# A four-layer graph network on one core: the order of the pieces on five engines and the PSUM banks, set anew

## The chip, the core and the metric

The kernel runs on one core of one Trainium2 chip. The metric is the device time of one execution in microseconds (us), as the median of several runs. The core has a matmul engine (PE, whose weight loads stand apart as PEld), a vector engine (DVE), a scalar engine (ACT), a general engine (POOL) and a queue engine (SP) that issues the transfers (DMAs). Each of them runs its own instructions strictly in order, and they meet through semaphores.

## What is computed

128 graphs of 128 nodes with 256 features go through four layers, each with a layer norm and a ReLU ahead of it and a residual sum behind it. Cut to what matters:

```python
h = jnp.maximum(_layernorm(x), 0.0); x = x + gat0(h, adj)        # 128 features of attention, 128 of h @ W
h = jnp.maximum(_layernorm(x), 0.0); x = x + message(h, adj)     # deg * (h @ Wi + b) + adj @ (h @ Wj)
h = jnp.maximum(_layernorm(x), 0.0); x = x + attention(h, adj)   # 8 heads of 32, masked softmax, Wo
h = jnp.maximum(_layernorm(x), 0.0); x = x + gat3(h, adj)        # single-head attention with leaky ReLU
```

## The kernel before

The 128 graphs are taken as 64 groups of two. All work on a group is cut into some 130 **pieces**, each a small function such as `cast_query(g)`, which waits for the semaphores it needs and issues its instructions. Every engine has a list called `slot`. The program walks `t` over the groups and, for each `t`, goes once through the list: `at(4, cast_query)` means that slot `t` runs `cast_query` on group `t - 4`. So a slot holds one piece of every kind, for groups that stand at different depths, and once the pipeline is full each engine does in a slot what one group costs. The numbers in `at` matter only relative to the others on the same engine; between the engines nothing but the semaphores sets the order.

Every operand of a matmul is kept as an fp16 high part and an fp16 low part and goes through the PE in transposed form. The transposition is done by DMA: `move0` to `move3` turn the normalised rows `h_rows` into `h_t` for the four layers (two halves of the slot's work), `move_heads_hi` and `move_heads_lo` turn the attention probabilities, and `move_out` turns the mixed heads (`mix_t`). With the load of `x` (`load_x`) and the store (`store_x`) the SP issues nine transfers in a slot, in a fixed order on one queue.

The stretch around the change, with the lines of the profile:

- ACT: `cast_query` (L1030) and `cast_key` (L1033) read what the PE's `make_query` and `make_key` left in PSUM. `keep_feat3_0` (L1095) and `keep_feat3_1` (L1099) keep the features of layer 3, `expo0` (L992, L995) is the softmax of layer 0, `norm0_1` (L973) and `norm0_0` (L964) normalise a new group, and `leaky3` (L1106, L1102) and `keep_probs0` (L1001) follow.
- POOL: `rows_hi0` (L1185) waits for `norm0`; behind it stand `rows_lo0` (L1189), three small pieces, `rows_hi2` and `rows_lo2` (L1245, L1249), which release `move2`, and then `rows_hi3` and `rows_lo3` (L1268, L1272), which release `move3`.
- SP: `move2` (L356), `store_x` (L376, waits for the last update of `x` on the DVE, L895), `load_x` (L315), `move3` (L372), `move_out` (L368, waits for `split_out_0` on the DVE, L864), `move1`, the two head transfers, `move0` (L342).
- PE: `make_value`, `feat0`, `make_key` (L523, waits for `move2`), `logit_rows0`, `make_query` (L508), `feat3_0` (waits for `move3`), `feat3_1`, `project_0` (waits for `move_out`), `project_1`, `turn_probs0_0`, `logit_rows3` (L410, L412), `turn_probs0_1`, `head_scores`. All triples of matmuls are issued from one helper (L403 to L405).

Eight PSUM banks hold all results of the PE. A table gives each kind of result its bank, and a piece that writes a bank waits until the last reader of it is through, for example

```python
def make_key(g):
    ...
    pe.wait_ge(move2_done[g % 2], 16 * (g // 2) + 16)
    if g >= 1:
        pe.wait_ge(split_head_3_done, g)      # key and scores of head 3 share bank 2
```

For group 0 alone some pieces carry the preparation of the weights with them: `norm0_0(0)` also makes the high part of two weights and waits for the load of `w_i`, the last weight that is loaded ahead of the loop.

Of the kernel before, what the change touches and what calls it, by code (L numbers as in the profile page):

```python
# [8 lines left out]
ALU = mybir.AluOpType  # L9
# [3 lines left out]
P = 128  # L13
# [8 lines left out]
FOLD = [0, 1, 2, 5]  # L22
# [10 lines left out]
PARTS = 7  # L33
# [9 lines left out]
def build(nc, x_in, adj, adj_t, w0, w0_t, a0, w_i, w_j, b1, w_q, w_k, b_qk, w_v, b_v, w_o, b_o, w3, w3_t, a3, out):  # L43
# [7 lines left out]
    with ctx:  # L51
# [102 lines left out]
        r0_ps = ps[4]  # L154
        p0_ps = ps[1]
        s0_ps = ps[3]
        mj_ps = ps[1]
# [3 lines left out]
        k_ps = ps[2]  # L161
        v_ps = ps[0]
        sc0_ps = ps[5]
        sc1_ps = ps[6]
        sc2_ps = ps[7]
# [3 lines left out]
        pr_ps = ps[4]  # L169
        f30_ps = ps[3]  # L170
        f31_ps = ps[7]
        r3_ps = ps[3]
        p3_ps = ps[0]
        s3_ps = ps[0]
        sc_ps = [sc0_ps, sc1_ps, sc2_ps, sc3_ps]

# [11 lines left out]


# [6 lines left out]
        norm0_0_done = sem("norm0_0_done")  # L196
# [4 lines left out]
        keep_feat0_done = sem("keep_feat0_done")  # L201
        logit_rows0_done = sem("logit_rows0_done")
        leaky0_0_done = sem("leaky0_0_done")
# [9 lines left out]
        add_feat0_done = sem("add_feat0_done")  # L213
        stats1_1_done = sem("stats1_1_done")
# [5 lines left out]
        relu_hi1_done = sem("relu_hi1_done")  # L220
        relu_lo1_done = sem("relu_lo1_done")
        move1_done = [sem(f"move1_done_{k}") for k in range(2)]
        message_source_done = sem("message_source_done")
        message_own_done = sem("message_own_done")
        keep_message_done = sem("keep_message_done")
        split_message_done = sem("split_message_done")
        gather_done = sem("gather_done")
        update1_own_done = sem("update1_own_done")
        update1_done = sem("update1_done")
        stats2_1_done = sem("stats2_1_done")  # L230
        mean_var2_done = sem("mean_var2_done")
        add_eps2_done = sem("add_eps2_done")
        power2_done = sem("power2_done")
# [5 lines left out]
        make_query_done = sem("make_query_done")  # L239
        make_value_done = sem("make_value_done")  # L240
# [7 lines left out]
        head_exp_0_done = sem("head_exp_0_done")  # L248
        head_max_1_done = sem("head_max_1_done")
        head_exp_1_done = sem("head_exp_1_done")  # L250
        head_exp_2_done = sem("head_exp_2_done")
        head_max_3_done = sem("head_max_3_done")
        head_exp_3_done = sem("head_exp_3_done")
        keep_head_0_done = sem("keep_head_0_done")
        keep_head_1_done = sem("keep_head_1_done")
        split_head_1_done = sem("split_head_1_done")
        keep_head_2_done = sem("keep_head_2_done")
        split_head_2_done = sem("split_head_2_done")
        keep_head_3_done = sem("keep_head_3_done")
# [5 lines left out]
        head_norm_0_done = sem("head_norm_0_done")  # L265
        head_sum_1_done = sem("head_sum_1_done")
        invert_heads_1_done = sem("invert_heads_1_done")
        head_norm_1_done = sem("head_norm_1_done")
        keep_out_0_done = sem("keep_out_0_done")
        split_out_0_done = sem("split_out_0_done")  # L270
# [5 lines left out]
        stats3_1_done = sem("stats3_1_done")  # L276
# [8 lines left out]
        feat3_0_done = sem("feat3_0_done")  # L285
        feat3_1_done = sem("feat3_1_done")
        keep_feat3_1_done = sem("keep_feat3_1_done")
        logit_rows3_done = sem("logit_rows3_done")
        leaky3_0_done = sem("leaky3_0_done")
# [3 lines left out]
        inv_sum3_done = sem("inv_sum3_done")  # L293
        turn_probs3_1_done = sem("turn_probs3_1_done")
        keep_probs3_done = sem("keep_probs3_done")
        gat_sum3_done = sem("gat_sum3_done")
        update3_0_done = sem("update3_0_done")
# [12 lines left out]
        def _(sp):  # L310
# [39 lines left out]
            def move1(g):  # L350
                sp.wait_ge(relu_lo1_done, g + 1)
                sp.dma_start(h1_t[g % 2][:, :, :], h1_rows[g % 2][:, :, :, :].rearrange("p h b d -> p (h b d)"), transpose=True).then_inc(move1_done[g % 2], 16)
# [21 lines left out]
            def store_x(g):  # L374
                sp.wait_ge(update3_0_done, g + 1)
                sp.dma_start(out_groups[g], x[g % XBUF][:, :, :]).then_inc(x_moved[g % XBUF], 16)  # L376

            def slot(at):
                at(0, load_x)
                at(7, move3)  # L380
                at(6, move_out)
                at(2, move1)
                at(5, move_heads_hi)
                at(5, move_heads_lo)
                at(0, move0)
                at(3, move2)
                at(7, store_x)
# [6 lines left out]
        def _(pe):  # L394
            def turn(bank, src, b):

                for c in range(KC):
                    last = pe.transpose(bank[:, (c * GROUP + b) * P:(c * GROUP + b + 1) * P], src[:, b, c * P:(c + 1) * P], ident[:, :])
                return last

# [35 lines left out]
            def feat0(g):  # L436
# [3 lines left out]
                if g >= 1:  # L440
                    pe.wait_ge(update0_1_done, g)
# [8 lines left out]
            def logit_rows0(g):  # L450
# [3 lines left out]
                if g >= 5:  # L454
                    pe.wait_ge(split_out_0_done, g - 4)
# [18 lines left out]
            def message_source(g):  # L474
                if g == 0:
                    pe.wait_ge(w_split, W_TURN.index("j") + 1)
                pe.wait_ge(move1_done[g % 2], 16 * (g // 2) + 16)
                for b in range(GROUP):
# [5 lines left out]
            def message_own(g):  # L484
                if g == 0:
                    pe.wait_ge(w_split, W_TURN.index("i") + 1)
                if g >= 4:
                    pe.wait_ge(update2_done, g - 3)
# [6 lines left out]
            def gather(g):  # L495
                pe.wait_ge(split_message_done, g + 1)
                pe.matmul(ag_ps[:, :], agg[:, :], mj_hi[g % 2][:, :], start=True, stop=False)
                last = pe.matmul(ag_ps[:, :], agg[:, :], mj_lo[g % 2][:, :], start=False, stop=True)
                last.then_inc(gather_done, 1)

            def make_query(g):
                if g == 0:
                    pe.wait_ge(bias_ready, 3)
                    pe.wait_ge(w_split, W_TURN.index("q") + 1)
                if g >= 2:
                    pe.wait_ge(split_out_1_done, g - 1)
                for e in range(KC):
                    pe.matmul(q_ps[:, e * GROUP * P:(e + 1) * GROUP * P], qk_bias[:, (0 + e) * P:(1 + e) * P], unit_rows[:, 0:GROUP * P],  # L508
# [7 lines left out]
            def make_key(g):  # L516
                if g == 0:
                    pe.wait_ge(w_split, W_TURN.index("k") + 1)
# [814 lines left out]
```

## Time and profile before

| | us |
|---|---|
| median of 3 runs | 1143.55 |
| lowest, highest | 1142.82, 1147.37 |
| the profiled execution: span from first to last instruction | 1144.0 |
| busy ACT, PE, DVE, POOL | 1056.3, 1054.0, 1043.0, 949.6 |
| between `cast_query` of slot 7 and of slot 64 (57 slots) | 943.71 |
| ahead of it, behind it | 103.44, 96.85 |

The profiled execution has no time of its own beside its span, which lies 0.45 us above the median of the runs, so the two are used as one. Three engines are busy over 91% of the span. An average over the span says little here, since the start and the end are latency and the middle is one slot repeated, so the middle is read slot by slot: the distance between two starts of one line is the length of a slot, and whatever makes a slot longer than the shortest ones is a wait.

### The profile page before, as it was taken

Reading aid. Unit: us, or ns where it says so; the run is one execution under the profiler, and the core shown is the slowest. Engines: PE = TensorE matmul, PEld = TensorE weight load, DVE = VectorE, ACT = ScalarE, POOL = GpSimd, SP = SyncE. Lnnn points to the kernel's source line nnn. Section 1 sums busy time; section 2 is a strip of 40 time slices with the busy share of each in tenths; the row PEclk is TensorE's granted clock in tenths of the full one; section 3 lists DMA queues with packets and bytes.
Section 4 is the critical chain, followed back from the end, with each engine's and each line's share of the span. In section 5 each row is a group of like instructions: output and inputs, shape, how many; then the busy total and the mean of one; then the engine's idle time right before and its main releaser. Section 6 shows DMA issues by size and latency. Waiting matters only on the chain.

```text
span 1144.0 us, 38802 instructions
## 1 busy us (share of the span) xinstructions
PE 1054.0 (92%) x14872; PEld 883.0 (77%) x14872; DVE 1043.0 (91%) x2911; ACT 1056.3 (92%) x3145; POOL 949.6 (83%) x1734
## 2 busy tenths in 40 slices
PE   4689999999999999999999999999999999999964
PEld 3467888788878878887887888888888888888752
DVE  4489999999999999999999999999999999999961
ACT  3489999999999999999999999999999999999862
POOL 3888899889989989988898988889888988998521
PEclk9899999999999999999999999999999999999997
DMA  5369999999999999999999999999999999999872
GB/s 149 68 110 167 180 177 182 167 187 171 181 176 178 171 169 182 180 179 168 182 167 179 183 178 173 169 189 171 174 176 183 170 168 190 180 174 156 151 139 51
DMA packets 643514, 190.05 MB, mean 166 GB/s; under 512 B 607232, under 2 KB 643328, under 8 KB 643328
## 3 DMA queue, kind: packets, MB, share of 16 engines
q1 hardware_dynamic: 642560, 187.24, 94.9%
q8 instruction: 117, 1.92, 0.7%
q14 instruction: 69, 0.57, 0.2%
q10 hardware_dynamic: 768, 0.33, 0.1%
HBM read 19.73 MB, written 16.78 MB: 32 GB/s over the span
## 4 chain that ended last, share of the span: by engine, by line
ACT 47%; DMA 16%; POOL 14%; PE 12%; DVE 9%; issue 3%; POOLq 0%; SPq 0%; DVEq 0%
DMA h_t<-h_rows 11%; PE ps L403 3%; DMA mix_t<-mix_rows 3%; PE ps L405 3%; PE ps L404 3%; ACT ps L1053 3%; ACT ps L1042 3%; ACT ps L1048 3%; ACT ps L1059 3%; POOL h_rows L1189 3%; POOL h_rows L1249 2%; ACT relu L973 2%; ACT relu L964 2%; ACT query_hi L1030 2%; ACT key_hi L1033 2%
## 5 line engine op out<-in xcount | busy, mean ns | idle before, releaser
L403 PE MATMUL ps<-w_hi,h_t 128*128 128x256 f16 (+2 forms) x1280 | 330.5, 265 | 31.4 <-DMA h_t<-h_rows 28.3
L404 PE MATMUL ps<-w_lo,h_t 128*128 128x256 f16 (+2 forms) x1280 | 329.5, 264 | 0.0
L405 PE MATMUL ps<-w_hi,h_t 128*128 128x256 f16 (+2 forms) x1280 | 326.4, 264 | 0.0
L403 PEld LDWEIGHTS ps<-w_hi,h_t 128*128 128x128 f16 x1280 | 125.3, 98 | 53.7 <-DMA h_t<-h_rows 33.0
L403 PE MATMUL ps<-h_t,w_hi 128*128 128x256 f16 x512 | 139.6, 273 | 0.0
L405 PE MATMUL ps<-h_t,w_lo 128*128 128x256 f16 x512 | 139.6, 273 | 0.0
L404 PE MATMUL ps<-h_t,w_hi 128*128 128x256 f16 x512 | 139.6, 273 | 0.0
L405 PEld LDWEIGHTS ps<-w_hi,h_t 128*128 128x128 f16 x1280 | 125.6, 98 | 14.3
L404 PEld LDWEIGHTS ps<-w_lo,h_t 128*128 128x128 f16 x1280 | 126.3, 99 | 13.2
L1185 POOL TENSOR_SCALAR h_rows<-relu 128x512 f16<-128x512 f32 x64 | 39.5, 618 | 64.3 <-ACT relu L964 64.3
L403 PEld LDWEIGHTS ps<-v_hi,head_t_hi 128*128 128x128 f16 x1024 | 79.9, 96 | 8.8 <-issue 2.3
L404 PEld LDWEIGHTS ps<-v_lo,head_t_hi 128*128 128x128 f16 x1024 | 78.7, 96 | 6.9 <-issue 0.3
L403 PE MATMUL ps<-v_hi,head_t_hi 128*128 128x33 f16 x1024 | 84.0, 178 | 0.0
L405 PE MATMUL ps<-v_hi,head_t_lo 128*128 128x33 f16 x1024 | 83.9, 177 | 0.0
L404 PE MATMUL ps<-v_lo,head_t_hi 128*128 128x33 f16 x1024 | 83.9, 177 | 0.0
L1048 ACT ACTIVATE ps<-ps,head_nmax 128x128 f32<-128x128 f32 x256 | 82.6, 527 | 0.0
L1221 POOL TENSOR_TENSOR x<-x,deg_b 128x512 f32<-128x512 f32 x64 | 81.6, 1275 | 0.0
L1241 POOL TENSOR_TENSOR x<-x,out_bias 128x512 f32<-128x512 f32 x64 | 81.3, 1270 | 0.0
L1053 ACT ACTIVATE ps<-ps,head_nmax 128x128 f32<-128x128 f32 x256 | 79.8, 484 | 0.0
L405 PEld LDWEIGHTS ps<-v_hi,head_t_lo 128*128 128x128 f16 x1024 | 78.6, 96 | 0.0
L1189 POOL TENSOR_TENSOR h_rows<-relu,h_rows 128x512 f16<-128x512 f32 x64 | 74.0, 1156 | 5.4
L1216 POOL TENSOR_TENSOR h_rows<-relu,h_rows 128x512 f16<-128x512 f32 x64 | 74.0, 1156 | 5.3
(181 smaller groups left out, 4622.4 us busy)
## 6 DMA issues: line engine op xcount, KB each, us to landing
x<-in_x SPq DMA_DIRECT2D x64, 256.0 KB, 3.9
out<-x SPq DMA_DIRECT2D x64, 256.0 KB, 2.7
h_t<-h_rows SPq DMA_TRANSPOSE x256, 3.6
head_t_hi<-head_hi SPq DMA_TRANSPOSE x64, 4.7
head_t_lo<-head_lo SPq DMA_TRANSPOSE x64, 6.2
mix_t<-mix_rows SPq DMA_TRANSPOSE x64, 3.4
w_f<-in_w_o SPq DMA_DIRECT2D x1, 256.0 KB, 4.1
w3t_f<-in_w_t SPq DMA_DIRECT2D x1, 256.0 KB, 3.8
```

What stands on the lines that cost most here:

```text
L403: pe.matmul(o, lh, rh, start=start, stop=False)
L404: pe.matmul(o, lh, rl, start=False, stop=False)
L405: return pe.matmul(o, ll, rh, start=False, stop=stop)
L1042: last = act.activation(sc0_ps[:, j * P:(j + 1) * P], sc0_ps[:, j * P:(j + 1) * P], ACT.Exp, bias=head_nmax[g % 2][:, 0, j:j + 1])
L1048: last = act.activation(sc1_ps[:, j * P:(j + 1) * P], sc1_ps[:, j * P:(j + 1) * P], ACT.Exp, bias=head_nmax[g % 2][:, 1, j:j + 1])
L1053: last = act.activation(sc2_ps[:, j * P:(j + 1) * P], sc2_ps[:, j * P:(j + 1) * P], ACT.Exp, bias=head_nmax[g % 2][:, 2, j:j + 1])
L1059: last = act.activation(sc3_ps[:, j * P:(j + 1) * P], sc3_ps[:, j * P:(j + 1) * P], ACT.Exp, bias=head_nmax[g % 2][:, 3, j:j + 1])
L1185: pool.tensor_scalar(h0_rows[g % 2][:, 0, :, :], relu0[g % 2][:, :, :], 1.0, 0.0, ALU.mult, ALU.add).then_inc(rows_hi0_done, 1)
L1189: pool.tensor_tensor(h0_rows[g % 2][:, 1, :, :], relu0[g % 2][:, :, :], h0_rows[g % 2][:, 0, :, :], ALU.subtract).then_inc(rows_lo0_done, 1)
L1216: pool.tensor_tensor(h1_rows[g % 2][:, 1, :, :], relu1[g % 2][:, :, :], h1_rows[g % 2][:, 0, :, :], ALU.subtract).then_inc(relu_lo1_done, 1)
L1221: pool.tensor_tensor(x[g % XBUF][:, :, :], x[g % XBUF][:, :, :], deg_b1[:, :].unsqueeze(1).to_broadcast([P, GROUP, D]), ALU.add)
L1241: pool.tensor_tensor(x[g % XBUF][:, :, :], x[g % XBUF][:, :, :], out_bias[:, :].unsqueeze(1).to_broadcast([P, GROUP, D]), ALU.add)
```

## The change

No operation is added, dropped or resized. On PE, DVE, ACT and POOL the list of pieces stands in another order, the banks are dealt out anew, and the waits and signals follow the new neighbours (a signal moves to whichever of two pieces comes last; a wait moves to whichever comes first).

```diff
-        r0_ps = ps[4]
+        r0_ps = ps[3]
-        mj_ps = ps[1]
+        mj_ps = ps[3]
-        k_ps = ps[2]
+        k_ps = ps[5]
-        pr_ps = ps[4]
-        f30_ps = ps[3]
-        f31_ps = ps[7]
+        pr_ps = ps[3]
+        f30_ps = ps[2]
+        f31_ps = ps[4]
...
             def norm0_0(g):
-                act.activation(relu0[g % 2][:, 0, :], x[g % XBUF][:, 0, :], ACT.Relu, bias=nshift0[g % 2][:, 0:1], scale=rstd0[g % 2][:, 0:1]).then_inc(norm0_0_done, 1)
+                act.wait_ge(shift0_done, g + 1)
+                act.activation(relu0[g % 2][:, 0, :], x[g % XBUF][:, 0, :], ACT.Relu, bias=nshift0[g % 2][:, 0:1], scale=rstd0[g % 2][:, 0:1])
                 if g == 0:
                     act.wait_ge(w0_ready, 1)
                     act.activation(w0_hi[:, :, :], w0_f[:, :, :], ACT.Copy, scale=WEIGHT_SCALE).then_inc(w0_hi_made, 1)
-                if g == 0:
                     hi_part("i", COL_WI, D)
...
             def slot(at):
                 at(0, load_x)
-                at(7, move3)
-                at(6, move_out)
...
-                at(7, store_x)
+                at(8, move3)
+                at(7, move_out)
...
+                at(9, store_x)
```

On the SP the nine transfers keep their order. With every other transfer shifted by one, `load_x` (still 0) fetches a group one slot earlier than before relative to the rest, and `store_x` (7 to 9) stores one slot later. On the PE `make_query` now stands ahead of `make_key` and waits for `move2`, `feat0` stands ahead of `make_value`, `feat3_1` ahead of `feat3_0`, and `turn_probs0_1` ahead of `logit_rows3`. On the DVE `stats0_1` moves back by about one slot, `split_value` goes ahead of `row_max0`, and `split_head_3` goes behind `split_out_0`. On POOL `add_deg_bias` moves from behind `rows_lo1` to a place ahead of `shift2`, and `add_out_bias` to a place behind `rows_lo1`.

ACT in the full pipeline, from `leaky0_0` to `keep_probs0` (`query_hi` is `cast_query`, `key_hi` is `cast_key`, `g_0` with 258 columns is `keep_feat3`, `prob_0` is `expo0`, `relu_1` is `norm0`). Before:

```order
L982 ACTIVATE leaky_0<-ps,g_0 128x128
L1030 ACTIVATE query_hi<-ps 128x512
L1033 ACTIVATE key_hi<-ps 128x512
L1095 ACTIVATE g_0<-ps 128x258
L1099 ACTIVATE g_0<-ps 128x258
L992 ACTIVATE prob_0<-leaky_0,nmax_0 128x128
L995 ACTIVATE prob_0<-leaky_0,nmax_0 128x128
L973 ACTIVATE relu_1<-x,nshift_1,rstd_1 128x256
L964 ACTIVATE relu_1<-x,nshift_1,rstd_1 128x256
L1106 ACTIVATE leaky_0<-ps,g_0 128x128
L1102 ACTIVATE leaky_0<-ps,g_0 128x128
L1001 ACTIVATE prob_t_0<-ps 128x256
```

The same stretch of ACT in the changed kernel, from `cast_query` to `leaky3_0`:

```order
L1022 ACTIVATE query_hi<-ps 128x512
L975 ACTIVATE leaky_0<-ps,g_0 128x128
L980 ACTIVATE leaky_0<-ps,g_0 128x128
L958 ACTIVATE relu_1<-x,nshift_1,rstd_1 128x256
L1026 ACTIVATE key_hi<-ps 128x512
L1089 ACTIVATE g_0<-ps 128x258
L984 ACTIVATE prob_0<-leaky_0,nmax_0 128x128
L987 ACTIVATE prob_0<-leaky_0,nmax_0 128x128
L1085 ACTIVATE g_0<-ps 128x258
L965 ACTIVATE relu_1<-x,nshift_1,rstd_1 128x256
L993 ACTIVATE prob_t_0<-ps 128x256
L1093 ACTIVATE leaky_0<-ps,g_0 128x128
```

One of the two `norm0` pieces now stands ahead of `cast_key`, the two `expo0` stand between the two `keep_feat3`, and both `leaky0` stand behind `cast_query`.

ACT at the start of the program, group 0 (`relu_0` is `norm0`, `w_hi` the weights, the second of them with the wait for `w_i`). Before:

```order
L973 ACTIVATE relu_0<-x,nshift_0,rstd_0 128x256
L964 ACTIVATE relu_0<-x,nshift_0,rstd_0 128x256
L967 ACTIVATE w_hi<-w_f 128x260
L960 ACTIVATE w_hi<-w_f 128x2x256
L977 ACTIVATE g_0<-ps 128x2x130
```

The same place in the changed kernel:

```order
L958 ACTIVATE relu_0<-x,nshift_0,rstd_0 128x256
L961 ACTIVATE w_hi<-w_f 128x260
L953 ACTIVATE w_hi<-w_f 128x2x256
L965 ACTIVATE relu_0<-x,nshift_0,rstd_0 128x256
L969 ACTIVATE g_0<-ps 128x2x130
```

The second half of the first `norm0`, which POOL's `rows_hi0` waits for, now stands behind the two weights.

DVE in the full pipeline, from the last update of `x` to `split_out_0` (`head_lo` is a `split_head`, `head_inv` and `ps<-ps,head_inv` are the normalisation of the heads, `mix_rows` is `split_out`). Before:

```order
L895 SCALAR_TENSOR_TENSOR x<-ps,inv_1,x 128x256
L842 TENSOR_TENSOR head_lo<-ps,head_hi 128x512
L855 RECIPROCAL head_inv<-ps 128x8
L786 TENSOR_TENSOR x<-ps,x 128x512
L846 RECIPROCAL head_inv<-ps 128x8
L859 TENSOR_TENSOR ps<-ps,head_inv 128x8x32
L850 TENSOR_TENSOR ps<-ps,head_inv 128x8x32
L819 TENSOR_REDUCE head_nmax<-ps 128x4
L868 TENSOR_TENSOR mix_rows<-ps,mix_rows 128x256
L864 TENSOR_TENSOR mix_rows<-ps,mix_rows 128x256
```

The same stretch of the DVE in the changed kernel:

```order
L890 SCALAR_TENSOR_TENSOR x<-ps,inv_1,x 128x256
L780 TENSOR_TENSOR x<-ps,x 128x512
L852 RECIPROCAL head_inv<-ps 128x8
L894 SCALAR_TENSOR_TENSOR x<-ps,inv_1,x 128x256
L839 RECIPROCAL head_inv<-ps 128x8
L856 TENSOR_TENSOR ps<-ps,head_inv 128x8x32
L843 TENSOR_TENSOR ps<-ps,head_inv 128x8x32
L816 TENSOR_REDUCE head_nmax<-ps 128x4
L861 TENSOR_TENSOR mix_rows<-ps,mix_rows 128x256
L848 TENSOR_TENSOR mix_rows<-ps,mix_rows 128x256
```

`split_head_3` has left this stretch (it follows two pieces later), and `update1` (`x<-ps,x`) stands ahead of the last update of layer 3.

## Rows read from the trace of the kernel before

**Rows 1.** The page: busy us (share) by engine; queue of instruction loads: packets, MB.

```profile
PE 1054.0 (92%) x14872; PEld 883.0 (77%) x14872; DVE 1043.0 (91%) x2911; ACT 1056.3 (92%) x3145; POOL 949.6 (83%) x1734
...
q8 instruction: 117, 1.92, 0.7%
```

**Rows 2.** Timeline of ACT, `cast_query` of four slots: start, duration, instruction, idle time.

```profile
103.44 0.76 ACT L1030 ACTIVATE query_hi<-ps 128x512 f16<-128x512 f32 x1
...
367.95 0.81 ACT L1030 ACTIVATE query_hi<-ps 128x512 f16<-128x512 f32 x1
...
384.00 0.99 ACT L1030 ACTIVATE query_hi<-ps 128x512 f16<-128x512 f32 x1
...
1047.15 0.82 ACT L1030 ACTIVATE query_hi<-ps 128x512 f16<-128x512 f32 x1
```

**Rows 3.** Waits in 103.4 to 1047.2, PE, DVE, POOL: us, times, longest.

```profile
PE ps L403 <- DMA h_t<-h_rows: 11.9, 13, 1.3
PE ps L523 <- DMA h_t<-h_rows: 10.7, 17, 0.9
PE ps L403 <- DMA mix_t<-mix_rows: 4.6, 9, 0.7
...
DVE stats L723 <- DMA x<-in_x: 6.1, 16, 1.0
...
POOL h_rows L1185 <- ACT relu L964: 56.5, 57, 1.8
```

**Rows 4.** Timeline of one long slot: ACT, SP, PE.

```profile
534.29 0.60 ACT L1030 ACTIVATE query_hi<-ps 128x512 f16<-128x512 f32 x1 [0.41 <-PE ps L405]
...
536.97 0.59 ACT L964 ACTIVATE relu<-x,nshift,rstd 128x256 f32<-128x256 f32 x1
...
542.60 1.24 SPq L356 DMA_TRANSPOSE h_t<-h_rows  x1
...
547.51 0.28 PE L523 MATMUL ps<-unit_rows,qk_bias 128*128 128x256 f16 x1 [0.83 <-DMA h_t<-h_rows]
...
551.11 0.60 ACT L1030 ACTIVATE query_hi<-ps 128x512 f16<-128x512 f32 x1 [0.41 <-PE ps L405]
...
553.87 0.27 PE L412 MATMUL ps<-mask,ident_b 128*128 128x256 bf16 x1
```

**Rows 5.** DMA views of 542:544, 576:577.5 (`move2`), 412.5:414 (`move3`): us to landing.

```profile
h_t<-h_rows SPq DMA_TRANSPOSE x1, 4.9
...
h_t<-h_rows SPq DMA_TRANSPOSE x1, 3.1
...
h_t<-h_rows SPq DMA_TRANSPOSE x1, 5.4
```

**Rows 6.** DMA view of 436 to 439: GB/s in 40 slices; instruction packets.

```profile
GB/s 195 232 191 208 195 218 433 191 225 171 167 82 27 0 0 0 0 0 7 7 7 10 7 10 10 10 10 7 14 143 287 294 283 290 300 283 290 294 290 276
...
q8 instruction: 1, 0.02, 2.0%
```

**Rows 7.** Timeline of ACT in a slot in which `move3` was late.

```profile
319.39 0.39 ACT L1095 ACTIVATE g<-ps 128x258 f32<-128x258 f32 x1 [0.38 <-PE ps L405]
320.05 0.39 ACT L1099 ACTIVATE g<-ps 128x258 f32<-128x258 f32 x1 [0.27 <-PE ps L405]
```

**Rows 8.** Timeline of DVE at `split_head_3`; waits of SP in 103.4 to 1047.2 for `move_out`.

```profile
527.20 0.68 DVE L842 TENSOR_TENSOR head_lo<-ps,head_hi 128x512 f16<-128x512 f32 x1
527.80 0.20 DVE L855 RECIPROCAL head_inv<-ps 128x8 f32<-128x8 f32 x1
...
SPq L368 <- DVE mix_rows L864: 26.6, 46, 1.1
```

**Rows 9.** Timeline of ACT at the start: `norm0_0` of group 0, `w_i`, `norm0_0` of group 1.

```profile
7.31 0.58 ACT L964 ACTIVATE relu<-x,nshift,rstd 128x256 f32<-128x256 f32 x1
...
13.23 0.63 ACT L960 ACTIVATE w_hi<-w_f 128x512 f16<-128x512 f32 x1 [3.91 <-DMA w_f<-in_w_i]
...
19.99 0.58 ACT L964 ACTIVATE relu<-x,nshift,rstd 128x256 f32<-128x256 f32 x1
```

More of the change, by code:

```diff
@@ L32 @@
 XBUF = 11
-PARTS = 7
+PARTS = 9
 COL_W3 = 0
@@ L394, in _ @@
         def _(pe):
[L395 to L399, printed above, removed]
             def triple(o, lh, ll, rh, rl, start, stop):
@@ L633, in slot @@
             def slot(at):
-                at(7, gat_sum3)
-                at(2, gather)
-                at(5, head_sum_1)
-                at(5, head_sum_0)
-                at(4, make_value)
-                at(0, feat0)
-                at(3, make_key)
-                at(0, logit_rows0)
-                at(3, make_query)
-                at(6, feat3_0)
-                at(6, feat3_1)
-                at(5, project_0)
-                at(5, project_1)
-                at(0, turn_probs0_0)
-                at(6, logit_rows3)
-                at(0, turn_probs0_1)
-                at(3, head_scores)
-                at(0, gat_sum0)
-                at(1, message_source)
-                at(6, turn_probs3_0)
-                at(6, turn_probs3_1)
-                at(1, message_own)
+                at(8, turn_probs3_0)
+                at(8, turn_probs3_1)
+                at(3, message_own)
+                at(8, gat_sum3)
+                at(3, gather)
+                at(6, head_sum_1)
+                at(6, head_sum_0)
+                at(1, feat0)
+                at(5, make_value)
+                at(4, make_query)
+                at(1, logit_rows0)
+                at(4, make_key)
+                at(7, feat3_1)
+                at(7, feat3_0)
+                at(6, project_0)
+                at(6, project_1)
+                at(1, turn_probs0_0)
+                at(1, turn_probs0_1)
+                at(7, logit_rows3)
+                at(4, head_scores)
+                at(1, gat_sum0)
+                at(2, message_source)
             run(slot)
@@ L941, in slot @@
-                at(2, split_message)
-                at(7, inv_sum3)
-                at(2, update1_own)
-                at(7, update3_1)
-                at(7, update3_0)
+                at(8, invert_heads_0)
+                at(8, head_norm_1)
+                at(8, head_norm_0)
+                at(7, head_max_1)
+                at(8, split_out_1)
+                at(8, split_out_0)
+                at(2, stats0_0)
+                at(7, split_head_2)
+                at(7, split_head_3)
@@ new lines, in slot @@
+                at(8, mean_var3)
+                at(6, head_max_3)
+                at(3, inv_sum0)
+                at(6, head_max_0)
+                at(3, update0_1)
+                at(3, update0_0)
+                at(3, stats1_1)
+                at(3, stats1_0)
+                at(9, inv_sum3)
+                at(3, mean_var1)
+                at(6, head_max_2)
+                at(4, split_message)
+                at(4, update1_own)
+                at(9, update3_0)
+                at(4, update1)
@@ L1121, in slot @@
             def slot(at):
+                at(3, norm1_0)
+                at(7, keep_out_1)
+                at(7, keep_out_0)
+                at(6, keep_head_2)
+                at(6, keep_head_3)
+                at(2, keep_feat0)
+                at(6, head_exp_1)
+                at(6, keep_head_0)
+                at(6, keep_head_1)
+                at(6, keep_value)
+                at(5, cast_query)
+                at(2, leaky0_0)
+                at(2, leaky0_1)
+                at(1, norm0_0)
+                at(5, cast_key)
+                at(8, keep_feat3_1)
+                at(2, expo0_0)
+                at(2, expo0_1)
+                at(8, keep_feat3_0)
+                at(1, norm0_1)
+                at(2, keep_probs0)
+                at(8, leaky3_0)
+                at(8, leaky3_1)
+                at(4, norm2_0)
+                at(4, norm2_1)
+                at(8, expo3_0)
+                at(8, expo3_1)
+                at(5, head_exp_3)
+                at(3, keep_message)
+                at(8, keep_probs3)
+                at(7, norm3_1)
                 at(7, norm3_0)
-                at(5, keep_head_3)
                 at(5, head_exp_0)
```

356 lines of the change are left out of this document (152 added, 204 removed).

## The prediction

> **What bounds the kernel now.** I read the busy times first. ACT, PE and DVE are each busy over 91% of the span [rows 1], so no single engine stands out and a new order can win only what waits cost. I then took the lengths of the slots, from the starts of one ACT line. From slot 7 to slot 64 there are 57 slots in 943.71 us, 16.56 us each, while the shortest, two of which stand side by side in the rows, take 16.05 us [rows 2]. In those ACT never waits, so 16.05 us is what ACT's own work costs and the least that any order of the same pieces can reach. The excess is 943.71 - 57 x 16.05 = 28.9 us. That is all that the middle of the program has to give, 2.5% of the time.
>
> Where it goes stands in the view of waits over the same stretch. The PE waits 11.9 us for `h_t` at L403 (nearly all of it `move3` at `feat3_0`), 10.7 us for `move2` at `make_key` and 4.6 us for `move_out` at `project_0`, together 27.2 us in 39 waits [rows 3]. That is almost the excess, so the slots are long because transposed operands land late. The DVE's 6.1 us for `x` come beside it [rows 3].
>
> Why they land late: a `move2` with nothing in its way takes 3.1 us, others 4.9, and a `move3` has taken 5.4 [rows 5]. In the stretch of 436 to 439 us the transfers fall from about 200 GB/s to between 0 and 10 for some 16 of 40 slices, 1.2 us, and one packet of instructions is loaded in that stretch [rows 6]. There are 117 such packets [rows 1], about 1.7 in a slot of 16.56 us, and they drift through the slot. So a transfer is late by about 1.2 us every few slots, whichever one the pause meets. The Trainium skill, page "Runtime: NRT & Kernel Launch", section "Instruction fetch mechanics", says that instructions come in blocks of 16 KiB and that the cost of crossing a block is mostly hidden. The trace agrees on the block (1.92 MB in 117 packets) and not on the cost to other transfers: they stand still for over 1 us.
>
> Why a late `move2` costs a slot: it closes a loop of one slot. In the long slot of the rows `cast_query` starts at 534.29, `norm0_0` ends at 536.97 + 0.59 = 537.56 (3.27), POOL's four row pieces lead to the issue of `move2` at 542.60 (5.04), it lands 4.9 later, `make_key` starts at 547.51, and `cast_query` at 551.11 (3.60) [rows 4]. The loop is 3.27 + 5.04 + 3.60 = 11.9 us and the landing: 15.0 with 3.1, 16.8 with 4.9. The first leaves 1.0 us to spare beside 16.05; the second is the slot that was measured. A pause of 1.2 us doesn't fit, and while lateness repeats, every slot pays.
>
> **The change part by part.** All operations stay, so I charge only moved waits, against the profiled span of 1144.0 us, which is 0.45 above the median.
>
> *`move2`.* `make_query` now comes first, and on ACT only `cast_key`, one `keep_feat3`, two `expo0`, the other `keep_feat3` and one `norm0` lie between the PE's second product and the end of `norm0`, since one `norm0` went ahead of `cast_key`. Against before that removes one cast and one `norm0` of about 0.5 us each: 3.27 becomes about 2.2. The loop is then 2.2 + 5.04 + 3.60 = 10.8 and the landing: 15.7 us with 4.9, under 16.05. What is late next is ACT's `leaky3`. It needs `logit_rows3`, which ended at 553.87 + 0.27 = 554.14, 6.63 us after `make_key` started [rows 4], and now has one transpose of 0.1 ahead of it. It stands behind `norm0`, so its wait reaches the next `move2` only through the rest of ACT's slot, some 15.9 us. This loop spans two slots: 6.8 + 15.9 + 5.0 = 27.7 and the landing; half of it is 16.3 us with 4.9. So a repeated late `move2` costs about 0.25 a slot instead of 0.75, while a single one after clean slots still stops the PE as before. Of 10.7 us I take 5 as gained; the bounds are 0 and 10.7.
>
> *`move3`.* Its place on SP and PE stays. In a late slot ACT waited 0.38 at the first and 0.27 at the second `keep_feat3` [rows 7], and both delayed `norm0`, POOL, and so the next slot's transfers. Now two `expo0` lie between them, which hide the second wait, and half of `norm0` has already run. The first late one in a row costs what it did, the next ones less. Of 11.9 us I take 4; bounds 0 and 11.9.
>
> *`move_out`.* It waits for `split_out_0` 46 times, 26.6 us [rows 8]. `split_head_3` has left the stretch ahead of it, 527.80 - 527.20 = 0.60 us of DVE time [rows 8], and `keep_head_3` the same stretch on ACT. The PE's longest wait for it is 0.7 [rows 3], so nearly all goes: 4 of 4.6 us; bounds 0 and 4.6. `split_head_3` and `keep_head_3` are covered where they went, since the head transfers wait for the pieces of head 1, still last. If that cover fails, the 0.6 comes back in the head transfers.
>
> *`x`.* The load is a slot earlier, so the 16 waits of 6.1 us go [rows 3]. DVE has less work than ACT: their busy times differ by 1056.3 - 1043.0 = 13.3 us [rows 1], about 0.2 a slot, and that already hid much of a mean wait of 6.1 / 16 = 0.38. I take 2; bounds 0 and 6.1. The store, now a slot late, waits for nothing, and SP reaches `load_x` sooner.
>
> *Neutral.* POOL's moved biases stand beside an idle of 56.5 us in 57 slots at `rows_hi0` [rows 3], 1.0 us each, enough for the 0.2 to 0.7 us that `rows_hi1` may now wait for `norm1_0`. The banks put `feat0`, ahead of `make_value` now, close behind `update1` on the DVE; by my count of the pieces it is just ready in time. Price if not: 0.1 to 0.3 a slot, as far as the PE has no slack. I take 0 and keep it for the range.
>
> *The start.* For group 0 the second half of `norm0` now stands behind the weights. It ended at 7.31 + 0.58 = 7.89; it will start behind the row at 13.23, which waited for `w_i`, so at about 13.75, and end at 14.33: 6.4 us later [rows 9]. All that follows hangs on it: `rows_hi0(0)`, `move0(0)`, the loads behind that on SP, `feat0(0)`, and `norm0` of group 1 (19.99 before [rows 9]). Nothing hides it. In the first slots, with engines part empty, the one-slot loop sets the pace and is 1.1 shorter; over about three of them I take back half of that, 1.5. So +5; bounds +3 and +6.4. The end of the program is one group's latency in the same order: 0.
>
> Sum: 1144.0 - 5 - 4 - 4 - 2 + 5 = **1134.0 us**, 0.8% faster. Bounds: 1144.0 - 28.9 + 3 = 1118 and 1144.0 + 6.4 = 1150.
>
> **The rivals.** *The gain is spent.* Lateness comes singly, a stopped PE is a loss wherever ACT's pieces stand, and only `move_out` and `x` pay: 1144.0 - 6 + 5 to 6.4, about 1144. For it: the places of `make_*`, `feat3` and `project` on the PE are as before, so the slack of a single transfer there hardly grows. Against it: the long slots of the trace stand in rows of three.
>
> *All is absorbed.* Every slot takes 16.05: 1144.0 - 28.9 + 5 = 1120. For it: the freed queue lets the head transfers start about 0.5 earlier, and there is less to wait behind. Against it: a PE that stops loses, and it has little to spare.
>
> *Slower: the store meets `move2`.* `store_x` no longer waits and `load_x` follows, so 512 KB always start inside the flight of `move2`. If that makes 5.5 of its landing in every slot, as the `move3` right behind a load took 5.4 [rows 5], the two-slot loop is (27.7 + 5.5) / 2 = 16.6, 0.04 over today, and the start adds 5: 1144.0 + 57 x 0.04 + 5 = 1151. It decides from a landing of 5.4 on. Against it: `move2` took 3.1 with a store issued 1.5 us behind it.
>
> *No lateness to absorb.* By the rule cited above, fetches are hidden, the late landings would be something that the order does not touch, and only the start would show: 1144.0 + 5 = 1149. The skill's page is "Runtime: NRT & Kernel Launch"; the pause in the rows speaks against it.
>
> **How the numbers follow.** Forecast (1126 to 1138) 0.52; gain spent 0.22; all absorbed 0.14; slower 0.08; no lateness 0.04. About 0.5%, 5.7 us, is what a measurement of this kernel tells from no change. Faster is 0.52 + 0.14 = 0.66, same 0.22 + 0.04 = 0.26, slower 0.08. The range of 8 in 10 goes from 1120, half of the absorbed case, to 1147, most of the spent one.
>
> **What would show it.** In the profile after: slots of 16.2 to 16.4 on average from `cast_query` to `cast_query`; PE waits for `move_out` and DVE waits for `x` near 0; waits for `move2` about half; long slots no longer in threes; the first `keep_feat0` and `move0(0)` some 5 to 6 us later. I am wrong if the PE's waits keep their 27 us, if a new wait of PE on DVE at `feat0` appears in most slots, if `move2` lands in over 5 us as a rule, or if the start is no later.

## The result, and the profile after

The changed kernel takes 1141.61 us, median of 20 runs (1139.83 to 1144.18), beside 1143.83 us (1140.67 to 1148.87) for the kernel before in 20 runs. The ratio is 0.9977, with a 95% interval of 0.9966 to 0.9988: faster by 0.2%, 2.2 us. The forecast was 1134.0, 0.8% faster, inside a range of 1120 to 1147. So the sign and the range held, and most of the gain did not come.

First the busy times and the instruction loads of the changed kernel, on the page (answering [rows 1]).

```profile
PE 1061.3 (93%) x14872; PEld 880.4 (77%) x14872; DVE 1045.9 (92%) x2911; ACT 1054.5 (93%) x3145; POOL 952.8 (84%) x1734
...
q8 instruction: 118, 1.93, 0.7%
```

No more and no less work, as the change says. The place of the gain and of the loss shows only by stages. The stages are cut at the starts of `cast_query`: up to its fourth one (the start), the 57 slots behind it (the middle), and the rest (the end). Here is the view of busy times by stretch, first of before, then of after; its columns are the stretch, its length, the busy time of PE, PEld, DVE, ACT and POOL with counts, the granted PE clock, the DMA share and GB/s.

```profile
0.00:103.44 103.44, 70.58 (x746) 55.43 (x747) 68.04 (x195) 62.82 (x163) 71.46 (x131) 0.95 0.60 117
103.44:1047.15 943.71, 914.21 (x13227) 774.54 (x13225) 913.72 (x2562) 931.02 (x2795) 843.66 (x1542) 1.00 1.03 176
1047.15:1143.97 96.82, 69.18 (x904) 53.02 (x902) 61.28 (x156) 62.46 (x192) 34.52 (x63) 0.90 0.66 118
```

```profile
0.00:106.16 106.16, 68.09 (x741) 53.61 (x742) 67.59 (x193) 62.70 (x160) 69.61 (x131) 0.97 0.55 117
106.16:1036.61 930.45, 917.96 (x13226) 770.60 (x13224) 916.36 (x2563) 928.05 (x2795) 845.51 (x1537) 1.00 1.04 178
1036.61:1139.77 103.16, 75.20 (x910) 56.17 (x908) 62.00 (x159) 63.75 (x193) 37.65 (x67) 0.83 0.64 115
```

The start is 2.7 us longer, the middle 13.3 shorter, the end 6.3 longer. The prediction had +5, -15 and 0. Its middle was nearly right and its end was wrong.

The waits in the middle of the changed kernel (answering [rows 3]; us, times, longest), PE and then DVE:

```profile
PE ps L496 <- DMA h_t<-h_rows: 5.9, 14, 0.9
PE ps L394 <- DMA h_t<-h_rows: 2.8, 8, 0.6
PE ps L394 <- DMA mix_t<-mix_rows: 2.4, 7, 0.7
```

```profile
DVE x L865 <- PE ps L396: 10.6, 29, 0.8
DVE head_lo L813 <- ACT head_hi L1038: 0.3, 1, 0.3
```

`move2` (L496 is `make_query`) fell from 10.7 to 5.9, `move3` from 11.9 to 2.8, `move_out` from 4.6 to 2.4, and the DVE's wait for `x` is gone. The transfers themselves are not faster: in slots 9 to 58 `move3` lands in 4.19 us on average before and after. It is the order that bears their lateness better.

### The profile page after: what moved, and what is told of

Same layout as the page of the kernel before. It is cut to its first block, busy times and chain, and to the rows that moved or that the text cites. A ratio compares the mean times of both kernels' runs of the same rounds, so it can differ in the third digit from the quotient of the medians.

```text
span 1139.8 us, 38857 instructions
## 1 busy us (share of the span) xinstructions
PE 1061.3 (93%) x14872; PEld 880.4 (77%) x14872; DVE 1045.9 (92%) x2911; ACT 1054.5 (93%) x3145; POOL 952.8 (84%) x1734
## 4 chain that ended last, share of the span: by engine, by line
ACT 56%; PE 13%; DMA 10%; DVE 9%; POOL 9%; issue 2%; SPq 1%; POOLq 0%; DVEq 0%
DMA h_t<-h_rows 6%; PE ps L394 4%; ACT ps L1063 4%; ACT ps L1053 3%; ACT ps L1035 3%; ACT ps L1043 3%; DMA mix_t<-mix_rows 3%; PE ps L396 3%; PE ps L395 3%; ACT relu L1004 2%; ACT relu L958 2%; ACT key_hi L1026 2%; ACT head_hi L1038 2%; ACT relu L965 2%; ACT mj_hi L1008 2%; ACT relu L998 2%
## 5 line engine op out<-in xcount | busy, mean ns | idle before, releaser
L1043 ACT ACTIVATE ps<-ps,head_nmax 128x128 f32<-128x128 f32 x256 | 79.5, 480 | 0.0
L394 PE MATMUL ps<-w_hi,mix_t 128*128 128x256 f16 x256 | 70.4, 275 | 6.6 <-DMA mix_t<-mix_rows 5.7
L1053 ACT ACTIVATE ps<-ps,head_nmax 128x128 f32<-128x128 f32 x256 | 75.6, 417 | 0.0
```

The source lines that it names most:

```text
L394: pe.matmul(o, lh, rh, start=start, stop=False)
L1043: last = act.activation(sc1_ps[:, j * P:(j + 1) * P], sc1_ps[:, j * P:(j + 1) * P], ACT.Exp, bias=head_nmax[g % 2][:, 1, j:j + 1])
L1053: last = act.activation(sc2_ps[:, j * P:(j + 1) * P], sc2_ps[:, j * P:(j + 1) * P], ACT.Exp, bias=head_nmax[g % 2][:, 2, j:j + 1])
```

## The experiments

All times are medians; the ratio is to the kernel before, run on the same chip in turn. The kernel before had medians of 1143.8, 1142.6, 1141.6 and 1143.1 in the four rounds (after; a_start, a_floor, a_store and b_sp; b_expo, b_norm0, a_start_ph128 and a_start_ph64; the last four rows), so kernels of different rounds are compared by their ratios. The stages come from the one profiled execution of each kernel, cut as above (us), whose time lies up to 2.4 us from the median of its kernel.

| kernel | start | middle | end | time | ratio (95%) |
|---|---|---|---|---|---|
| before | 103.4 | 943.7 | 96.8 | 1143.8 | 1 |
| after | 106.2 | 930.5 | 103.2 | 1141.6 | 0.9977 (0.9966 to 0.9988) |
| a_start | 101.3 | 930.0 | 102.7 | 1135.6 | 0.9947 (0.9929 to 0.9966) |
| a_floor | 107.5 | 930.2 | 101.3 | 1141.9 | 0.9998 (0.9985 to 1.0011) |
| a_store | 106.5 | 942.2 | 103.0 | 1155.4 | 1.0121 (1.0095 to 1.0146) |
| b_sp | 103.7 | 937.3 | 98.7 | 1141.7 | 1.0000 (0.9985 to 1.0014) |
| b_expo | 104.9 | 937.9 | 98.1 | 1140.5 | 0.9988 (0.9978 to 0.9997) |
| b_norm0 | 110.2 | 965.1 | 99.6 | 1176.3 | 1.0307 (1.0286 to 1.0328) |
| a_start_ph128 | 106.6 | 930.5 | 100.5 | 1138.6 | 0.9977 (0.9965 to 0.9989) |
| a_start_ph64 | 102.8 | 929.3 | 98.4 | 1134.6 | 0.9939 (0.9924 to 0.9954) |
| a_start_s64 | 103.1 | 928.3 | 99.5 | 1133.6 | 0.9921 (0.9900 to 0.9941) |
| a_start_s32 | 100.9 | 931.7 | 101.0 | 1135.4 | 0.9934 (0.9913 to 0.9956) |
| b_s64 | 103.9 | 942.0 | 101.0 | 1146.5 | 1.0038 (1.0022 to 1.0053) |
| b_s96 | 103.5 | 939.3 | 104.7 | 1148.1 | 1.0041 (1.0027 to 1.0056) |

**The start (a_start).** The weights of group 0 go back behind both halves of `norm0`.

```diff
             def norm0_0(g):
...
-                if g == 0:
-                    act.wait_ge(w0_ready, 1)
-                    act.activation(w0_hi[:, :, :], w0_f[:, :, :], ACT.Copy, scale=WEIGHT_SCALE).then_inc(w0_hi_made, 1)
-                    hi_part("i", COL_WI, D)
             def norm0_1(g):
...
+                if g == 0:
+                    act.wait_ge(w0_ready, 1)
+                    act.activation(w0_hi[:, :, :], w0_f[:, :, :], ACT.Copy, scale=WEIGHT_SCALE).then_inc(w0_hi_made, 1)
+                    hi_part("i", COL_WI, D)
```

> The changed kernel with the two weights of group 0 moved behind norm0_1(0), as before the change. Theory (the late start goes straight through): move0(0) is issued at 9.9 again instead of 16.3, the third cast_query comes 2 to 3 us earlier than at 90.4, the start of the middle at 103.5 instead of 106.2, and the whole time falls by 2 to 3 us. Rival (the pipeline takes the delay back until it is full, or it is lost elsewhere): the time stays within 1 us.

The ACT timeline at the start, changed kernel first (L953 waits for `w_i`, L965 is the second half of `norm0`), then a_start (L961 is that half):

```profile
13.09 0.63 ACT L953 ACTIVATE w_hi<-w_f 128x512 f16<-128x512 f32 x1 [3.67 <-DMA w_f<-in_w_i]
13.63 0.59 ACT L965 ACTIVATE relu<-x,nshift,rstd 128x256 f32<-128x256 f32 x1
```

```profile
7.24 0.58 ACT L961 ACTIVATE relu<-x,nshift,rstd 128x256 f32<-128x256 f32 x1
```

The delay is 13.63 - 7.24 = 6.4 us, as predicted, and 106.2 - 101.3 = 4.8 of it reach the middle. The span falls by 5.7 (1139.77 to 1134.07). Of the time the two ratios give 0.3%, 3.4 us, with intervals that touch; the medians, 6.0 apart, are of different rounds. Expected were 2 to 3, since only 2.7 had been seen as lost at the start. Against before the start is now 2.1 shorter: the other part of the new order saves something while the pipeline fills. How much is not sure, since with the code shifted, below, the same order starts in 100.9 to 103.1 (a_start, a_start_s64, a_start_s32) and that of before in 103.4 to 103.9.

**A wait inside ACT's own slot (a_floor).** The clean slots of the changed kernel take 16.21 to 16.23, not 16.05. ACT in one of them, where L1085 is `keep_feat3_0`, L965 `norm0_1`, L993 `keep_probs0` and L1093 `leaky3_0`; then the PE's `logit_rows3` (L401, L403), which needs the first and which the last needs:

```profile
304.69 0.62 ACT L1085 ACTIVATE g<-ps 128x258 f32<-128x258 f32 x1
304.96 0.84 ACT L965 ACTIVATE relu<-x,nshift,rstd 128x256 f32<-128x256 f32 x1
305.46 0.62 ACT L993 ACTIVATE prob_t<-ps 128x256 f32<-128x256 f32 x1
305.95 0.39 ACT L1093 ACTIVATE leaky<-ps,g 128x128 f32<-128x128 f32 x1
...
309.70 0.43 ACT L1107 ACTIVATE prob_t<-ps 128x256 f32<-128x256 f32 x1
309.96 0.65 ACT L1081 ACTIVATE relu<-x,nshift,rstd 128x256 f32<-128x256 f32 x1
```

```profile
305.37 0.43 PE L401 MATMUL ps<-ident,g 128*128 128x128 f32 x2
305.64 0.27 PE L403 MATMUL ps<-mask,ident_b 128*128 128x256 bf16 x1
```

`keep_feat3_0` ends at 305.31, the PE starts at 305.37 and ends at 305.64 + 0.27 = 305.91, `leaky3_0` starts at 305.95. A keep of this shape otherwise lets the next piece start 0.26 later (309.70 to 309.96), here 0.49. So ACT loses 0.23 us in such a slot, and no view of waits lists it, since `keep_probs0`, which ends at 305.46 + 0.62 = 306.08, overlaps it.

```diff
-                at(1, norm0_0)
                 at(5, cast_key)
...
                 at(8, keep_feat3_0)
+                at(1, norm0_0)
                 at(1, norm0_1)
                 at(2, keep_probs0)
```

> The changed kernel with one ACT piece moved: norm0_0 stands directly ahead of norm0_1, no longer ahead of cast_key. In the changed kernel the clean slots take 16.21 us, not 16.05. Theory (a wait inside ACT's own slot): ACT keeps the second half of the features of layer 3, the PE turns it in logit_rows3, and leaky3 waits for that with only norm0_1 and keep_probs0 to do meanwhile, 0.23 us too few in every slot. With norm0_0 as a third piece there the clean slots fall to 16.0 to 16.1, the middle (57 slots) from 930.5 to between 921 and 926, the time by 5 to 9 us. Rival (the PE is at its own work of 16.2 in a slot): clean slots stay at 16.21 and the time stays within 2 us. Second rival (the gain of the change came from norm0_0 ahead of cast_key): waits of the PE for move2 grow again and the middle gets longer than 930.

The clean slots fell to 16.09 to 16.12, and the middle did not move (930.2 for 930.5). Nor did the time fall: the ratio is 0.9998, for 0.9977 of the changed kernel. A clean slot of after and one of a_floor, by the starts of `cast_query`:

```profile
301.88 0.81 ACT L1022 ACTIVATE query_hi<-ps 128x512 f16<-128x512 f32 x1
...
318.11 0.81 ACT L1022 ACTIVATE query_hi<-ps 128x512 f16<-128x512 f32 x1
```

```profile
418.05 0.79 ACT L1022 ACTIVATE query_hi<-ps 128x512 f16<-128x512 f32 x1
...
434.15 0.88 ACT L1022 ACTIVATE query_hi<-ps 128x512 f16<-128x512 f32 x1
```

What the clean slots won (57 x 0.11 = 6.3) the others lost: the middle lies 930.5 - 57 x 16.21 = 6.5 over its clean slots in after and 930.2 - 57 x 16.10 = 12.5 in a_floor. The PE's waits for transposes grew beside it, from 11.1 to 13.0 us, for `move2` from 5.9 to this:

```profile
PE ps L496 <- DMA h_t<-h_rows: 7.1, 18, 0.8
```

So the wait inside the slot is real, and the expected gain of 5 to 9 us did not come. Two readings are left. A late transfer may have cost that time anyway; or a_floor gave back what the change had won by `norm0_0` ahead of `cast_key`, which was its second rival. No run has the one without the other, and which loop sets the common 16.32 is not settled.

**SP alone (b_sp), and the store put back (a_store).** The first puts only the SP list of the change into the kernel before; the second takes one number of it back.

```diff
-                at(7, move3)
-                at(6, move_out)
...
+                at(8, move3)
+                at(7, move_out)
...
+                at(9, store_x)
```

```diff
-                at(9, store_x)
+                at(8, store_x)
```

> The kernel before with the SP order of the change alone: load_x a slot earlier and store_x a slot later than the rest. By the prediction the 6.1 us in which the DVE waits for x go and the time falls by 2 us (bounds 0 and 6). The rival that the store, which now waits for nothing, starts inside the flight of move2 would make slots 0.04 longer, 2 us in all. In the last slots the store now follows move_out: 1 to 2 us longer there.

> The changed kernel with store_x back in its old slot (8 instead of 9), so that the store no longer follows the move_out and move3 of the last groups. Theory (the store meets the last transposes): the last move_out lands in 3.2 instead of 4.8 and the stretch behind the last cast_query falls from 56.6 to about 55; the clock of 0.71 there and the order of the heads keep the rest of the 3.9 us that it grew by. Rival (the end is long for its clock and its order alone): the stretch stays at 56 to 57. In the middle SP waits again for the update in each slot: between 0 and 0.1 us a slot, 0 to +6 us.

In b_sp the DVE's wait for `x` is gone and the PE's for `move3` falls from 11.9 to 7.7, since SP stands less at the store ahead of `load_x` and `move3` (10.1 us in the middle, for 21.2). The profiled middle is 6.4 shorter, the end 1.9 longer, and the time the same within 0.15%, where 2 us less were expected. In a_store the waits of SP in the middle show why the change needs its late store (L373 is `store_x`):

```profile
SPq L373 <- DVE x L894: 82.4, 57, 1.7
SPq L353 <- POOL h_rows L1237: 69.5, 55, 2.0
```

With the new DVE order the last update ends later, SP would stand 1.4 us at the store in every slot, and `move3` behind it would be late: the PE's waits for it grow from 2.8 to 11.6 us and the middle by 11.8, where 0 to 6 was expected. The end did not get shorter (103.0 for 103.2): the store is not what makes it long.

**ACT's pieces alone (b_norm0, b_expo).** In the kernel before, `norm0_1` ahead of `cast_key`; or both `expo0` between the two `keep_feat3`.

```diff
+                at(0, norm0_1)
                 at(4, cast_key)
...
-                at(0, norm0_1)
```

```diff
                 at(7, keep_feat3_0)
-                at(7, keep_feat3_1)
                 at(1, expo0_0)
                 at(1, expo0_1)
+                at(7, keep_feat3_1)
```

> The kernel before with one ACT piece moved: norm0_1 ahead of cast_key, so that the one-slot loop over move2 is shorter by one piece of 0.5 us. By the prediction's term for move2 (two such steps 5 us) the PE's waits for move2 fall from 10.7 to about 8, the middle from 943.7 by 2 to 3 us. Rival (a late landing stops the PE wherever ACT's pieces stand): both stay, within 1.5 us.

> The kernel before with both expo0 between the two keep_feat3, as in the change. By the prediction's term for move3 ACT's waits at the second keep_feat3 (3.2 us in 12 slots) go, and the time falls by 1 to 2 us. Rival (the bubble): leaky3, which hangs on the second keep_feat3, then has only the two norm0 as cover, ACT waits about 0.2 us in each slot, the clean slots grow from 16.05 to about 16.2, and the time stays or grows, up to 5 us.

b_norm0 is 3% slower, and its middle 21.4 longer where 2 to 3 less were expected. The PE's wait for `move2` did fall, to 7.8, as expected, but the views of waits of ACT and the DVE show what came instead: `norm0_1` (L973) now stands ahead of POOL's `shift0` (L1181), and ACT itself waits for it in 55 of 57 slots; L808 waits for `cast_key`, now later by that piece and its wait:

```profile
ACT relu L973 <- POOL nshift L1181: 27.0, 55, 0.8
DVE key_lo L808 <- ACT key_hi L1033: 46.4, 57, 1.1
```

It says that this move does not pay by itself, not what it is worth in the new order of POOL and the DVE; the term for `move2` was not isolated. b_expo is faster by 0.1%: `move3` falls from 11.9 to 6.0 and `move_out` rises from 4.6 to 8.6. The bubble that the rival expected in each slot did not come (the shortest slots take 15.97).

**The end: moving the code, not the order (a_start_ph128, a_start_ph64, a_start_s64, a_start_s32, b_s64, b_s96).** Before, the last six `move_out` landed in 3.0 to 3.3; in the changed kernel in 4.3, 5.0, 3.2, 3.9, 3.0 and 4.8. The DMA view of the last one (GB/s in 40 slices, of 0.14 us in after and 0.10 us in before), after and then before:

```profile
GB/s 184 185 36 0 0 0 0 0 11 156 212 201 192 138 143 0 0 0 0 0 0 6 7 9 9 9 11 177 287 289 332 387 410 372 380 254 0 0 0 0
...
q8 instruction: 1, 0.02, 1.1%
...
mix_t<-mix_rows SPq DMA_TRANSPOSE x1, 4.8
```

```profile
GB/s 215 210 212 220 205 210 210 215 177 215 129 18 0 8 77 212 220 210 215 212 210 223 195 210 202 174 200 134 3 0 0 0 0 0 0 0 0 0 0 0
...
mix_t<-mix_rows SPq DMA_TRANSPOSE x1, 3.3
```

In after the transfers fall to between 0 and 11 GB/s for 12 slices, 1.65 us, in the middle of this one, with a 16 KB packet of instructions in the window; before, the transpose (the second stretch of some 210 GB/s) ran through, with no such packet. a_floor, a_start and a_store, whose instructions stand at nearly the same places, show late landings for the same transfers (4.3, 4.4 and 4.1 us for the 59th; 4.8, 5.0 and 4.7 for the 60th). Over the whole traces, before has 70 stops of 0.7 us or more in which the transfers of this queue move under 15 GB/s while a transpose is in flight, and all 70 have a 16 KB packet within 1.5 us; in after it is 64 of 65. With the packets shifted in time at random it would be 25 to 29. A packet is 16 KB, and 29744 PE instructions go with 118 packets, 252 each, and 256 with the 500 others (498 of them for semaphores) that the trace has of the PE. The Trainium skill, page "Runtime: NRT & Kernel Launch", section "Instruction fetch mechanics", gives a block of 16 KiB as 256 instructions, which agrees. In after, a_start, a_floor and a_store the fourth packet from the end comes when 28972 PE instructions (matmuls and weight loads) have started, the same count in all four. So the place of a pause is set by the count of PE instructions ahead of it. That can be moved without touching the order: by waits that are already met, at the start.

```diff
+                    for _ in range(128):
+                        pe.wait_ge(w0_split, 1)
                 pe.wait_ge(move0_done[g % 2], 16 * (g // 2) + 16)
```

```diff
             pe.wait_ge(ident_made, 2)
+            for _ in range(64):
+                pe.wait_ge(ident_made, 2)
```

The first stands in `feat0` for group 0 (ph128, and ph64 with 64), the second at the head of the PE (s64, s32, s96).

> The changed kernel with its start mended (as a_start) and 128 waits that are already met ahead of the first feat0 on the PE, where the PE idles anyway. The order of all work stays; only the place of every later instruction in the PE's stream moves on by 128, half of the 256 PE instructions that one packet of instruction load holds on average (30244 in 118). Theory (the end is long because the pauses of the instruction loads fall into the last move_outs, which landed in 4.4, 5.0, 3.4, 4.0, 3.3, 4.2): other transfers are hit, most of the last six move_outs land in about 3.2, and the stretch from the 61st cast_query to the end falls from 102.7 by 2 to 5 us, and the time with it; the middle stays within 3 us of 930. Rival (the end is long for the order on the engines): that stretch stays within 1 us of 102.7, and so does the time of 1135.6.

> As a_start_ph128 with 64 waits, a quarter of a packet. Theory: the landings of the last six move_outs change again, and the length of the end with them, in whichever direction, by over 1 us; the middle stays within 3 us of 930. Rival: the end stays within 1 us of 102.7.

> The changed kernel with its start mended and 64 met waits at the very start of the PE, in the 6.0 us in which it waits for its first load, so that they should cost nothing (in a_start_ph64 they delayed the first feat0). Theory: the start is that of a_start, 101.3, the middle 929 to 931, and the end that of a_start_ph64, 98.4 give or take 1; the time about 1133, the fastest so far. Rival (that end came from the later start): the end is 102 to 103 and the time 1135.6 as in a_start.

> The same with 32 waits, an eighth of a packet. Theory: start 101.3, middle 929 to 931, the end somewhere between 97 and 103 according to which transposes the pauses meet; late landings among the last move_out and move2 go with a long end. Rival: 102.7 whatever the shift.

> The kernel before with 64 met waits at the very start of the PE. Theory (its end of 96.85 was short since no pause met one of its last six move_outs): start 103.4, middle within 3 of 942, and the end gets longer, by 0 to 4 us, where a pause now meets one of the last move_outs. Rival (the order of before makes a short end): the end stays at 96 to 98 whatever the shift.

> The same with 96 waits. Theory and rival as for b_s64; taken together the two show how far the end of the kernel before moves with the place of the instructions alone.

The ends of b_s64, b_s96 and a_start_s64, by stretch:

```profile
1045.95:1146.94 100.99, 72.70 (x905) 55.12 (x902) 61.30 (x156) 62.88 (x192) 34.59 (x63) 0.84 0.65 113
```

```profile
1042.80:1147.48 104.68, 76.07 (x905) 57.25 (x902) 61.61 (x156) 63.02 (x192) 35.08 (x64) 0.80 0.60 109
```

```profile
1031.34:1130.81 99.47, 73.67 (x910) 55.84 (x908) 62.05 (x159) 63.71 (x193) 37.75 (x67) 0.85 0.61 118
```

The kernel before, with nothing changed but the place of its instructions, ends in 96.8, 101.0 or 104.7 us and takes 1143.1, 1146.5 or 1148.1 in one round. The changed order ends in 103.2, 102.7, 98.4, 100.5, 99.5 or 101.0. The two means are 100.8 and 100.9. The other runs fall in line: b_sp, b_expo and b_norm0, whose instructions stand about where those of before do, end in 98.1 to 99.6, and a_floor and a_store, which stand as the changed kernel, in 101.3 and 103.0. In either order, then, the end changes with the place of the code: moved, the short end got longer and the long one shorter. An effect of the order itself of 1 or 2 us is not excluded, since each end is of one profile.

Which transposes the pauses met is only in part what was expected. In b_s64 the last six `move_out` landed in 3.1 to 3.5, about as before; a `move3` was late there. In b_s96 it was a `move2` and a `move3` (the `move3` of the 62nd group took 5.1, and 3.2 before):

```profile
q8 instruction: 1, 0.02, 1.8%
...
h_t<-h_rows SPq DMA_TRANSPOSE x1, 5.1
```

Late landings are not all of it. By the rows above the PE is idle in the end for 27.6 us before and 28.0 after, 28.3 in b_s64, 28.6 in b_s96, 25.8 in a_start_s64. What grows with the end is the time in which the PE is busy: 69.2 before, then 75.2, 72.7, 76.1, 73.7, at a granted clock of 0.90 before and 0.83, 0.84, 0.80, 0.85. The clock stands at one of two levels (2.4 and 1.2 GHz), and the matmuls of `gat_sum3` (L630) in the end of before show what the lower one costs, first with a granted clock of 1.00, then of 0.50:

```profile
1069.70 1.13 PE L630 MATMUL ps<-g,prob_t 128*128 128x256 f32 x4
...
1111.04 2.07 PE L630 MATMUL ps<-g,prob_t 128*128 128x256 f32 x4 [0.47 <-ACT prob_t L1119]
```

So of the 6.3 us by which the end of after is longer, 6.0 are the PE at work, for longer at the lower level, and 0.3 are idle. Whether the moved pauses bring the lower clock about, and how much of the end each of the two costs, was not tried apart.

So the long end of the changed kernel goes with where its code is cut into packets, and the short one of before was luck. Whether the place acts through the late landings, the clock or both is open. The size fell outside what was expected for b_s96 (up to 4 us; it was 7.9), and the middle of b_s96 is 4.4 shorter than that of before, so the middle too may move by a few us with the place. The starts do as well: a_start_s64 was expected at 101.3 and has 103.1. The 128 waits delayed the first `feat0` to 20.20, where a_start has it at 14.99.

a_start_s64, the changed order with the start mended and 64 met waits at the head of the PE, has the lowest ratio: 1133.56 us, 0.9921 of before (0.9900 to 0.9941). The intervals of a_start, a_start_ph64 and a_start_s32 overlap with it.

## Why the prediction was right and wrong

- **What bounds the kernel: right.** Slots are long for late transposes, and these for pauses at instruction packets. The prediction had one packet beside one pause; the count of all pauses shows that they go together, and the runs with moved code that landings in the end move with the place of the code. In the middle no such run was made for a single wait.
- **The middle: nearly right as a sum, not by its terms.** Forecast 15 us, measured 13.3, a slot of 16.32 (16.2 to 16.4 was said). The waits fell by 4.8 for `move2` (5 said), 9.1 for `move3` (4 said), 2.2 for `move_out` (4 said) and 6.1 for `x` (2 said), 22.2 together, while the clean slots grew from 16.05 to 16.21 (57 x 0.16 = 9.1) by a wait that was missed: the prediction counted the two `expo0` between the two `keep_feat3` as cover, and not that `logit_rows3` then hangs on a piece with 0.23 too little behind it. a_floor took the wait away and the middle stayed, so what the wait alone costs is not shown. And 16.05 was not the least that the same pieces can reach: b_expo has slots of 15.97.
- **SP: the waits went as said, the gain is not confirmed, and the coupling was missed.** Alone in the kernel before it shortens the profiled middle by 6.4, and the time by nothing measurable, so the 2 us that were said are not confirmed. But "the store, now a slot late, waits for nothing" is not a free extra: with the new DVE order an early store would cost 11.8 in the middle.
- **The start: right in kind, half the size.** `move0(0)` came 6.4 later, as worked out. Of +5, +2.7 was seen: in the profiles the delay cost 4.8, not 6.4, and the rest of the change took back 2.1, for which 1.5 had been set. Starts of one order differ by up to 2 us with the place of the code.
- **The end: wrong, and the main error.** "The end of the program is one group's latency in the same order: 0" measured +6.3 in the profiles. The step that failed is to take the one end that was profiled, 96.8, as the length of that latency. The same order with its code moved by 64 or 96 instructions ends in 101.0 or 104.7, and the changed order in 98.4 to 103.2. The prediction knew that a pause costs 1.2 us where a transfer has no slack, but it did not ask which transfers of the end the pauses meet, nor what the granted clock is there (0.90 before, 0.83 after): 6.0 of the 6.3 are time in which the PE is busy.
- **The base.** The span was taken as the time. In the runs after, the time is 1.8 above the span (1141.58 for 1139.77), so the profiled execution of before was about 1.9 above its median. The profiles differ by 4.2, the medians by 2.2, and the terms above, read from single profiles, are good to about 2 us.

- **The rivals.** The measured time lies closest to "the gain is spent", 1144, but not for its reason: the waits did fall. "The store meets `move2`" did not come (it lands in 3.55 on average in slots 9 to 58, 3.70 before). "No lateness to absorb" fell: the PE's waits for transposes went from 27.2 to 11.1. The new wait of the PE at `feat0` did not appear.

With -13.3, +2.7 and +6.3 the span is 1139.8; with nothing for the end it would have been 1133.4, where 1134.0 was forecast.

## What to carry to other kernels

In a kernel whose slots are balanced to a per cent, read the ends apart from the middle, and do not take one profile's fill or drain as the latency of the order: pauses at instruction packets sit at fixed counts of instructions, so an edit that adds or drops some tens of them moves the pauses; 64 and 96 more made the kernel before slower by 4 to 5 us. Before an order is called better by under 0.5%, time it at two or three shifted places of its code. Read the granted clock of the end beside its landings. And where a piece is slipped between two others as cover, look for who waits for the second one.

## What was not expected of the hardware

- 64 or 96 waits that are already met, at the head of the PE, made the kernel before slower by 0.38% and 0.41%. In the mended changed kernel 64 of them made no difference clear of noise (0.9921 for 0.9947, with intervals that overlap).
- 128 such waits hold the PE for at least 5.2 us (14.99 to 20.20 for the first `feat0`), so over 0.04 us each.
- ACT can lose 0.23 us in a slot with no idle time in the profile, since the piece ahead of the wait (305.46 to 306.08) still runs when the late one starts (305.95).
- In the end of the program the PE's idle time stays at 26 to 29 us in the five rows shown, and its busy time goes from 69 to 76 us as the granted clock goes from 0.90 to 0.80.
